# Routed up projections of a mixture of experts as three products of high and low parts, with the low weight parts fetched for each tile

### What does this kernel compute?

```python
s, g = attention(xn), silu(moe(xn))      # second layer; the first has a dense feed-forward in place of moe
x = x + s * g
...
def _L1_ffn_ref(x, gate_w, gate_b, w1_shared, w2_shared, w3_shared, w1_routed, w2_routed, w3_routed):
    TOP_K = 4
    logits = jnp.einsum('ed,btd->bte', gate_w, x)
    scores = jax.nn.sigmoid(logits) + gate_b
    weights, indices = jax.lax.top_k(scores, TOP_K)
    weights = weights / weights.sum(-1, keepdims=True)
    shared_out = jax.nn.silu(x @ w1_shared) * (x @ w3_shared) @ w2_shared
    one_hot = jax.nn.one_hot(indices, n_experts, dtype=x.dtype)
    router_probs = (weights[..., None] * one_hot).sum(-2)
    h1 = jnp.einsum('btd,edc->btec', x, w1_routed)
    h2 = jnp.einsum('btd,edc->btec', x, w3_routed)
    h3 = jax.nn.silu(h1 * h2)
    experts_out = jnp.einsum('btec,ecd->bted', h3, w2_routed)
    routed_out = jnp.einsum('bted,bte->btd', experts_out, router_probs)
    return shared_out + routed_out
```

### What was edited?

The up weights of the experts are split ahead of time. In the batches SyncE loads them in six groups of up to three experts, ScalarE rounds each group to its high parts, GpSimd subtracts to get the low parts, and SyncE stores both parts in a scratch in DRAM and waits for that. The high parts of all 16 experts (and the down weights, still float32) are loaded to on-chip memory before the routed tiles. The low parts of a tile's expert, 352 KB, are fetched for each tile, into one of three buffers, by a number that SyncE now reads from the table of experts. The rows of a tile are split by ScalarE (high) and VectorE (low, a new instruction for each tile), and the up projection is six float32r products where it was two float32 products. Rows are transposed two tiles ahead instead of one, the rows and results have four buffers instead of eight, and SyncE's order in a step is: low parts of tile i-1, result of tile i-6, rows of tile i.

```diff
-EW = KD * 2 * HE + 2 * D
+UW = KD * 2 * HE
+EW = UW + 2 * D
 NS = NT
 CELLS = (NE + 1) * NT
 NTILE = TOPK * NT + NE - 1
-GROUP = 8
+GROUP = 4
 NG1 = (NTILE + GROUP - 1) // GROUP
 PACK = 4
 ROUTE = 18
-UNIT0 = GROUP * (NG1 - 1)
+UNIT0 = NTILE - 7
+STAGED = (3, 3, 3, 3, 3, 1)
...
+        stage_full = region(XT_END, LATE)("stage_full", [P, 3, UW])
+        stage_l = region(XT_END, LATE)("stage_l", [P, 3, UW], F32R)
+        stage_h = region(LOW - 3 * UW * 4, LOW)("stage_h", [P, 3, UW], F32R)
...
-        experts = sc("experts", [P, NE, EW])
+        xTl = region(XT_END, LATE)("xTl", [P, 2, KD, P], F32R)
+        ex_up, ex_dn = sc("ex_up", [P, NE, UW], F32R), sc("ex_dn", [P, NE, 2 * D])
...
-        xT = sc("xT", [P, 2, KD, P])
+        xTh = sc("xTh", [P, 2, KD, P], F32R)
+        up_l = sc("up_l", [P, 3, UW], F32R)
...
+        up_dram = nc.dram_tensor("up_scratch", [2, NE, P, UW], F32).ap()
...
+            def load_up(r):
+                e = staged(r)
+                sp.dma_start(stage_full[:, 0:len(e), :], pack_experts[e[0]:e[-1] + 1, :, 0:UW].rearrange("e p n -> p e n"))\
+                  .then_inc(stage_loaded, 16)
+            def store_up(r):
+                e = staged(r)
+                sp.wait_ge(up_made, parts_made(r + 1))
+                for s, part in enumerate((stage_h, stage_l)):
+                    sp.dma_start(up_dram[s, e[0]:e[-1] + 1].rearrange("e p n -> p e n"),
+                                 part[:, 0:len(e), :].bitcast(F32)).then_inc(up_stored, 16)
+                sp.wait_ge(up_stored, 32 * (r + 1))
             spread(1, 0)
+            load_up(0)
             clear_cells(1)
             spread(1, 1)
...
+            def load_up_h(first, end):
+                sp.dma_start(ex_up[:, first:end, :].bitcast(F32), up_dram[0, first:end].rearrange("e p n -> p e n"))\
+                  .then_inc(experts_loaded, 16)
+            def load_down(first, end):
+                sp.dma_start(ex_dn[:, first:end, :], pack_experts[first:end, :, UW:EW].rearrange("e p n -> p e n"))\
+                  .then_inc(experts_loaded, 16)
             last = NB - 1
             for b in range(1, last):
                 spread(b + 1, 0)
+                store_up(b - 1)
+                if b < len(STAGED):
+                    load_up(b)
+                else:
+                    sp.dma_start(raw[:, 1, :], pack_attn[0]).then_inc(raw_loaded[1], 16)
                 store_norm(b - 1)
...
-            for e in range(5):
-                load_expert(e)
+            load_up_h(0, 9)
...
-            for e in range(5, 10):
-                load_expert(e)
+            load_up_h(9, NE)
             sp.wait_ge(yT0_ps, NB)
             sp.wait_ge(down_ps, NJ * NB)
-            for e in range(10, NE):
-                load_expert(e)
+            for first in (0, 8):
+                load_down(first, first + 8)
...
+            def load_up_l(i):
+                after(sp, up2_ps, NS + i - 2 if i >= 3 else 0)
+                sp.dma_start(up_l[:, i % 3, :].bitcast(F32), up_dram[1, bass.ds(expert_of(i), 1)].rearrange("a p n -> p (a n)"))\
+                  .then_inc(up_loaded[i % 3], 16)
             sp.wait_ge(tables_made, 1)
+            packed = nc.values_load_multi_w_load_instructions(
+                tile_pack[0:1, :], engines=[mybir.EngineType.SP], min_val=0, max_val=NE ** PACK - 1,
+                skip_runtime_bounds_check_because="four numbers of experts, each under sixteen, as base-16 digits")[1]
+            def expert_of(i):
+                return (packed[i // PACK] >> (4 * (i % PACK))) & (NE - 1)
             c = cells(0, GROUP)
             for sent in cells_sent:
                 sp.wait_ge(sent, 16 * TT * TOPK * NB // 2)
             for j in range(GROUP):
                 load_rows(j, j, c[j])
-            for g in range(1, NG1):
-                count = min(GROUP, NTILE - GROUP * g)
-                c = cells(GROUP * (g - 1), GROUP + count)
-                for j in range(GROUP):
-                    if j < count:
-                        load_rows(GROUP * g + j, j, c[GROUP + j])
-                    store_rows(GROUP * (g - 1) + j, j, c[j])
-            for j in range(count):
-                store_rows(GROUP * g + j, j, c[GROUP + j])
+                if j < 3:
+                    load_up_l(j)
+            for g in range(1, NG1 + 2):
+                first = max(0, GROUP * (g - 2))
+                c = cells(first, min(NTILE, GROUP * (g + 1)) - first)
+                for i in range(GROUP * g, GROUP * (g + 1)):
+                    if 3 <= i - 1 < NTILE:
+                        load_up_l(i - 1)
+                    if 0 <= i - 6 < NTILE:
+                        store_rows(i - 6, (i - 6) % GROUP, c[i - 6 - first])
+                    if i < NTILE:
+                        load_rows(i, i % GROUP, c[i - first])
             sp.dma_start(raw[:, 0, :], pack_attn[1]).then_inc(raw_loaded[0], 16)
...
             def rows_T(i, j):
                 pe.wait_ge(xg_loaded[j], 16 * (i // GROUP + 1))
-                after(pe, xT_sb, i - 1)
+                after(pe, xTl_sb, i - 1)
                 for k in range(KD):
                     last = pe.transpose(six[:, j % 2, k * P:(k + 1) * P], xg[:, j, k * P:(k + 1) * P], ident[:])
                 last.then_inc(xg_ps, 1)
-            def weights(e, first, count):
-                return experts[:, bass.ds(e, 1), first:first + count].rearrange("p a n -> p (a n)")
+            def weights(w, e, first, count):
+                return w[:, bass.ds(e, 1), first:first + count].rearrange("p a n -> p (a n)")
             def expert_up(m, i, j, e):
                 pe.wait_ge(u2_sb, m - 1)
-                pe.wait_ge(xT_sb, i + 1)
+                pe.wait_ge(xTl_sb, i + 1)
+                pe.wait_ge(up_loaded[i % 3], 16 * (i // 3 + 1))
+                o, r = banks[j % 2][:, 0:2 * HE], j % 2
                 for k in range(KD):
-                    last = pe.matmul(banks[j % 2][:, 0:2 * HE], xT[:, j % 2, k, :], weights(e, k * 2 * HE, 2 * HE),
-                                     start=k == 0, stop=k == KD - 1)
+                    c = slice(k * 2 * HE, (k + 1) * 2 * HE)
+                    pe.matmul(o, xTh[:, r, k, :], weights(ex_up, e, k * 2 * HE, 2 * HE), start=k == 0, stop=False)
+                    pe.matmul(o, xTl[:, r, k, :], weights(ex_up, e, k * 2 * HE, 2 * HE), start=False, stop=False)
+                    last = pe.matmul(o, xTh[:, r, k, :], up_l[:, i % 3, c], start=False, stop=k == KD - 1)
                 last.then_inc(up2_ps, 1)
...
             pe.wait_ge(rth_sb, NB)
             rows_T(0, 0)
+            rows_T(1, 1)
             pe.wait_ge(slot_sb, NB + 1)
-            pe.wait_ge(experts_loaded, 16 * NE)
+            pe.wait_ge(experts_loaded, 16 * N_EXPERT)
             for i in range(NTILE):
                 j, m = i % GROUP, NS + i
                 expert_up(m, i, j, expert_of(i))
-                if i < NTILE - 1:
-                    rows_T(i + 1, (j + 1) % GROUP)
+                if i < NTILE - 2:
+                    rows_T(i + 2, (j + 2) % GROUP)
                 expert_down(m - 2, m % 2, expert_of(i - 2) if i >= 2 else None)
...
+            def up_hi(r):
+                n = len(staged(r))
+                act.wait_ge(stage_loaded, 16 * (N_W2 + r + 1))
+                act.activation(stage_h[:, 0:n, :], stage_full[:, 0:n, :], ACT.Copy).then_inc(up_made, 1)
...
                 values(b, par)
+                if b <= len(STAGED):
+                    up_hi(b - 1)
                 if final:
                     raw_ready(act, 0)
+                    act.wait_ge(up_stored, 32 * len(STAGED))
                     act.activation(sh_h[:], raw[:, 0, 0:KD * 2 * HE], ACT.Copy).then_inc(sh_hi, 1)
                 heads_T(b, 0)
...
             rows_T(0, 0)
+            rows_T(1, 1)
             for i in range(NTILE):
                 m = NS + i
                 expert_linear(m, m % 2)
-                if i < NTILE - 1:
-                    rows_T(i + 1, (i + 1) % 2)
+                if i < NTILE - 2:
+                    rows_T(i + 2, i % 2)
                 expert_tanh(m, m % 2)
...
+            def rows_lo(i, r):
+                dve.wait_ge(xT_sb, i + 1)
+                lo(xTl[:, r, :, :].rearrange("p k t -> p (k t)"), six[:, r, 0:KD * P],
+                   xTh[:, r, :, :].rearrange("p k t -> p (k t)")).then_inc(xTl_sb, 1)
...
+            rows_lo(0, 0)
+            rows_lo(1, 1)
             for i in range(NTILE):
                 m = NS + i
                 expert_hidden(m, m % 2)
+                if i < NTILE - 2:
+                    rows_lo(i + 2, i % 2)
                 hidden_T(m - 1, (m - 1) % 2)
                 expert_silu(m, m % 2)
...
+            def up_lo(r, parts):
+                if r < len(STAGED):
+                    pool.wait_ge(up_made, parts_made(r) + 1)
+                    for n in parts:
+                        if n < STAGED[r]:
+                            pool.tensor_tensor(out=stage_l[:, n, :], in0=stage_full[:, n, :],
```

(39 more changed lines are left out.)

### Where does the old version spend its time?

One profiled execution on the slowest core, in us unless ns is written; L12 is line 12 of the kernel. 1 busy time (PEld: TensorE's weight loads), 2 busy tenths in 40 slices (PEclk: granted clock), 3 DMA queues, 4 the chain that ended last, 5 costly groups with the idle time before them and its releaser, 6 DMA issues.

```text
span 1248.0 us, 26659 instructions
## 1 busy us (share of the span) xinstructions
PE 1202.7 (96%) x9948; PEld 1055.1 (85%) x9948; DVE 841.3 (67%) x1691; ACT 599.5 (48%) x1353; POOL 498.4 (40%) x489
## 2 busy tenths in 40 slices
PE   7999999999987999999999999999999999999997
PEld 6788888888776777777789999999999999999996
DVE  5657777777676343443478888787887767777686
ACT  4344443444433455555545455554555455556443
POOL 3022433442445000000076776677664544454442
PEclk8999999999999999999999999999999999999999
DMA  8555624652657233333221111011010000000001
GB/s 260 195 165 175 201 86 139 212 172 76 228 205 302 72 102 106 107 102 105 77 94 33 54 35 60 26 62 33 26 60 1 34 2 1 1 2 1 1 27 43
DMA packets 66717, 114.93 MB, mean 92 GB/s; under 512 B 7968, under 2 KB 36512, under 8 KB 65440
## 3 DMA queue, kind: packets, MB, share of 16 engines
q1 hardware_dynamic: 60448, 96.45, 22.9%
q0 software_dynamic: 6144, 16.79, 4.1%
HBM read 48.85 MB, written 60.16 MB: 87 GB/s over the span
## 4 chain that ended last, share of the span: by engine, by line
PE 84%; issue 5%; POOL 3%; DVE 3%; ACT 2%; another core or an unknown queue 2%; DMA 1%; SPq 0%; POOLq 0%; ACTq 0%; DVEq 0%
PE bank L852 8%; PE six L869 7%; PE bank L931 5%; PE bank L929 5%; PE bank L930 5%; PE six L970 4%; PE bank L472 2%; PE bank L1007 2%; PE bank L1005 2%; PE bank L1006 2%; PE bank L942 2%; PE bank L941 2%; PE bank L943 2%; PE six L971 2%; PE six L994 2%
## 5 line engine op out<-in xcount | busy, mean ns | idle before, releaser
L1854 DVE TENSOR_TENSOR sq<-xs 128x512 f32<-128x512 f32 x128 | 131.1, 1024 | 39.5 <-ACT xs L1351 39.5
L2076 POOL TENSOR_TENSOR rstd<-msq,half_pow 128x8 f32<-128x8 f32 x64 | 105.9, 1655 | 96.0 <-DVE msq L1861 94.0
L1332 ACT ACTIVATE pT<-six,rstd 128x256 f32<-128x256 f32 x128 | 60.7, 475 | 169.0 <-PE six L971 169.0
L2088 POOL TENSOR_TENSOR pT<-pT,tri_mul 128x512 f32<-128x512 f32 x64 | 82.0, 1281 | 142.6 <-ACT pT L1380 142.6
L852 PE MATMUL bank<-experts,xT 128*128 x316 | 109.6, 469 | 0.8 <-ACT xT L1276 0.8
L2001 POOL TENSOR_TENSOR hid_l<-hid,hid_h 128x256 fp32r<-128x256 f32 x64 | 50.0, 782 | 147.6 <-ACT hid_h L1107 147.5
L929 PE MATMUL bank<-bw_h,xT1h 128*128 128x512 f32 x256 | 105.6, 412 | 0.8 <-ACT v L1356 0.8
L1420 DVE TENSOR_TENSOR yT1l<-six,yT1h 128x512 fp32r<-128x512 f32 x64 | 44.3, 692 | 84.4 <-ACT yT1h L1385 84.4
L931 PE MATMUL bank<-bw_l,xT1h 128*128 128x512 f32 x256 | 100.3, 392 | 0.0
L930 PE MATMUL bank<-bw_h,xT1l 128*128 128x512 f32 x256 | 99.9, 390 | 0.0
L2079 POOL TENSOR_TENSOR qn<-xs,rstd 128x256 f32<-128x256 f32 x128 | 91.4, 735 | 5.0
(11 more groups left out here) (324 smaller groups left out, 3827.5 us busy)
## 6 DMA issues: line engine op xcount, KB each, us to landing
cells_scratch<-zeros SPq DMA_DIRECT2D x8, 4352.0 KB
xg<-cells_scratch SPq DMA_DIRECT2D x79, 128.0 KB, 2.0
cells_scratch<-y SPq DMA_DIRECT2D x79, 128.0 KB, 1.7
experts<-pack_experts_dram SPq DMA_DIRECT2D x16, 608.0 KB
raw<-pack_attn_dram SPq DMA_DIRECT2D x8, 1024.0 KB
qkA<-qkc SPq DMA_DIRECT2D x64, 64.0 KB, 2.4
w_full<-pack_w_dram SPq DMA_DIRECT2D x4, 512.0 KB, 7.1
out_dram<-x_all SPq DMA_DIRECT2D x8, 256.0 KB, 2.2
```

The costliest lines, as they stand in the source:

```text
L1854: dve.tensor_tensor(out=sq[:, tt, :], in0=x_qk, in1=x_qk, op=ALU.mult).then_inc(sq_sb, 1)
L2076: pool.tensor_tensor(out=rstd[:, r, :], in0=msq[:, r, :], in1=half_pow[:], op=ALU.pow).then_inc(rstd_sb, 1)
```

### How long did it take before?

| | |
|---|---|
| time, median of 3 | 1248.89 us (1246.27 to 1249.02) |
| profiled execution: its own time, its span | 1249.74 us, 1248.0 us |
| PE, DVE, ACT, POOL busy | 1202.7, 841.3, 599.5, 498.4 us |
| chain that ended last | PE 84%, issue 5%, POOL 3%, DVE 3% |
| 60 to 350 us (batches): PE, ACT, POOL busy | 280.17, 119.47, 101.16 of 290 us; DMA share 0.47, 157 GB/s |
| 372 to 418 us (shared tiles): PE busy | 36.55 of 46 us; DMA share 0.65, 248 GB/s |
| 418 to 625 us (routed tiles): PE, ACT, DVE, POOL busy | 205.04, 108.95, 84.00, 0.13 of 207 us; DMA share 0.31, 97 GB/s |
| wait of PE for GpSimd's low parts, 60 to 350 us | 2.9 us in all |

### What was expected?

The prediction took TensorE to bound the routed tiles, with added work beside it mostly hidden. It summed 1249 - 14 (products) + 3 (preparation) + 1.5 (table read) to about 1239 us, range 1227 to 1262.

### Did it help?

Run time went up by 2.3%.

The changed kernel took 1276.46 us (median of 8, 1274.15 to 1280.59), the kernel before 1248.77 us: a ratio of 1.0227, 95% interval 1.0209 to 1.0245. It is slower by 28 us. The profiled execution took 1276.82 us, its span is 1275.0 us.

The account below looks back on a forecast made before the run.

Parts of the forecast that it names:

- The gain of the products: Up projection in routed tiles: six rounded products take 1.05 us instead of 1.23, giving back 0.18 us a tile, about 14 us.
- The preparation of the parts: Making the parts in the batches before the tiles: 3 us on the path, plus 1.5 us for the longer table read.
- SyncE's chain and the transfers cost nothing: Routed tiles: SyncE's three transfers and table reads, some 1.9 us, fit under the 2.35 us tile; waits possible but no wall.
- The transfers' share: Routed tiles: at 608 KB a tile, about 265 GB/s, the DMA engines would be about three quarters busy.
- The rival: Routed tiles: SyncE's chain or the low parts' landing sets the tile at 2.75 us, costing 17 us, about 1270; slower, chance 0.28.

### Why was the prediction wrong?

The prediction was 1239 us, faster by 10; measured were 1276.46 us against 1248.77, slower by 28. TensorE took 230.8 us for the routed tiles where it took 203.2, and nothing else moved by a microsecond.

**The main cause** is that TensorE waits for rows, since two things came together: SyncE asks for the rows late, and the low parts' traffic makes them land late. The request for the rows of tile i stands behind the store of the result of tile i-6. That store waits until ScalarE has copied the result, and the down projection that makes it stands behind the transposes of the last rows. So landing, transposes, down projection, copy, store and next request form a ring, one turn for two tiles: 2.55 us of it are engines and issues, the rest is the landing. The low parts' traffic lifted the landing from 2.0 to 3.0 us (median), the tile rose from 2.53 to 2.73 us (median; mean 2.89), and TensorE waited 34.2 us for rows.

Taking away either one was enough to give back the loss. With the request put ahead of the store, and nothing else changed, the kernel took the time of the kernel before (ratio 1.0001, 0.9989 to 1.0013). With only 64 of the 704 columns of low parts fetched for a tile, in the order of the change, it took 0.9982 of it (0.9969 to 0.9995), and with both 0.9852, where TensorE alone set the median tile at 2.26 us. Counted from the run with both, the late request alone costs 0.0130 of the time, the traffic alone 0.0149, and the two together 0.0375, some 47 us. The order is the part that two swapped lines mend.

**The gain of the products: right in kind, somewhat small.** Forecast was that six rounded products take 1.05 us up to what follows, where two float32 products took 1.23 us, 14 us in all. Measured were 1.04 us (VectorE's new subtraction, estimated at 0.4 us, took 0.42 and cost nothing). Not counted was that the product after the hidden values' transposes starts 0.07 us earlier. The unhindered tile is 2.26 us against 2.53, 0.27 us or 21 us over 78 steps; the run with early rows and small low parts was 17 us faster than the kernel before, with one tile of 5.59 us in its trace, so the gain is real and was there to be lost.

**The preparation of the parts: too dear.** Forecast were 3 us in the batches and 1.5 us for a longer table read, from 2.15 us of GpSimd for each of 16 experts and 13 us of ScalarE in all. GpSimd took 1.70 us for one expert; it worked 28 us more and ScalarE 11 us more there (128.76 against 101.16 us, 130.87 against 119.47), but TensorE reached the first routed tile at 418.04 us against 418.75, so none of it was on the path. The extra traffic, forecast at 17 MB (220 against 157 GB/s, some 18 MB over the 290 us), cost nothing there either.

**SyncE's chain and the transfers cost nothing: the step that failed.** Both stood at nothing in the sum; in the tiles they took the gain and 27.6 us more. The prediction added the three issues at 0.54 us and the table read to 1.9 us and set that against a tile of 2.35 us. That is what SyncE has to do, not when it is let do it. Each issue stands behind its own wait, and SyncE stood 67.7 us at the store for ScalarE while the request for the next rows stood behind it. In the kernel before it stood there even longer, 114.1 us, and it cost nothing, since rows were sent for far ahead: the last request left at 602.2 us and its rows were transposed at 614.9 us. After the change, with four buffers and this order, the last request left at 637.1 us for transposes at 639.8 us.

The transfers' share was forecast at about three quarters at 265 GB/s, from 0.31 at 97 GB/s in the routed tiles and 0.65 at 248 GB/s in the shared ones. A straight line through the two gives 0.69, and in proportion to the routed tiles it would be 0.85. The second is nearer to what came: 0.71 at 212 GB/s in the changed kernel, 0.79 at 236 GB/s with the request put ahead of the store, and 0.86 at 254 GB/s (420 to 600 us) with the rows ahead of store and low parts. The prediction took from its share that waits are possible but no wall, and asked neither how long a landing becomes at that share nor what lead it has.

The Trainium skill, "DMA: Bandwidth & Descriptors", section "Anatomy of one DMA — SWDGE (gpsimd) path", says that DMA engines don't wait on semaphores and that any such wait is made by the issuing sequencer before it hands the transfer over. The trace agrees: the store left at 529.05 us, 0.15 us after ScalarE's copy had ended (528.90 us), and the row request 0.54 us behind it (529.59 us). The Trainium skill, "DMA: Bandwidth & Descriptors", section "Latency and other measured facts", puts the access latency of HBM at 0.2 us on average and 2 us at high load. The rise of the landing by 1.0 us when the traffic rose from 97 to 212 GB/s goes the same way, though no run here splits a landing into its parts.

**The other side was named, and its number came near in part by luck.** The rival, with the chance of 0.28 for slower, said that SyncE's chain or the landing of the low parts sets the tile, at 2.75 us, and gave 1270 us. The tile came out at 2.73 us, but that is the median; the mean is 2.89 us (225.1 us over 78 steps), and the tiles lost 27.6 us where the rival had 17, while its 4.5 us of preparation cost nothing. Its reason was that the rows are sent for behind 352 KB of low parts. That place in the queue is the smaller matter: putting the rows ahead of the store gave back 0.0226 of the time, putting them ahead of the low parts too only 0.0054 more (to 0.9947, 0.9927 to 0.9967), and their landing was still 3.7 us. What it lacked is the store's wait for ScalarE ahead of the request. The low parts' traffic as such, wherever it stands in the queue, is the other half of the cause.

**What stays open.** With the rows' request early, full low parts still cost 12 to 18 us against small ones. The transfers are then 0.8 busy (0.79 and 0.81 from 418 to 625 us) and the landings 3.7 to 3.8 us for the rows and 4.0 to 4.2 us for the low parts; which of bandwidth, buffers of low parts, or late stores sets that, no run here tells apart. A part is still SyncE's: with the rows ahead of the store alone, 5% of the chain of waits are its table reads of about 0.9 us for four tiles. That the rows have four buffers instead of eight was not varied either, so what the fewer buffers cost is not shown.

### What carries over to other kernels?

When an engine that issues transfers gets one more in a step, write down for each issue which wait stands ahead of it in program order, and from there the lead in time that the transfer has; the sum of the issue times doesn't show it. Put requests that something will wait for ahead of stores that themselves wait for a result, and count how many tiles of lead the buffers and the order leave. And compare the lead with the landing at the new traffic, not with the old one.

### What did the runs show of the hardware?

- The landing of the same 128 KB read grew with the traffic around it: 2.0 us (median) at 97 GB/s in the tiles, 3.0 us at 212 GB/s, 3.8 us at 236 GB/s; with small low parts (121 GB/s) it was 2.1 us again.
- Sending a 128 KB read ahead of the 352 KB one in the same queue, in place of behind it, changed its median landing only from 3.8 to 3.7 us.
- Six float32r products of 352 columns hold TensorE 1.04 us up to the transposes behind them, two float32 products of the same columns 1.23 us.
- In two of the traces TensorE's granted clock fell from full speed to the 1.2 GHz level behind a wait for rows: after one of 2.57 us it was 0.59 and 0.56 in the two stretches from 460 to 464 us, after one of 2.0 us it was 0.50 from 449 to 452 us. In the changed kernel a wait of 2.67 us that ended at 519.41 us was not followed by such a fall.
- SyncE's read of the table from on-chip memory took 0.91 us (median of 22, 0.30 to 1.30 us).
